# An order of steps for each engine, weights laid out anew, gated values in PSUM and plain float32 first products, with the down-weight butterfly ahead of LN1's second half

## Chip, cores, metric

One Trainium2 chip. The same program runs on all 8 cores; the metric is the device time of the slowest core in microseconds.

## The reference

A macaron block on x of shape (2, 1024, 256), float32, with one set of FFN weights used twice:

```
x = x + 0.5 * ffn(layernorm(x))
x = x + attn(layernorm(x))
x = x + 0.5 * ffn(layernorm(x))

ffn:  x = fwht(x * SU_ug) / 64
      up, gate = x @ W_up.T * (s_up * 64), x @ W_gate.T * (s_gate * 64)     # 256 -> 1024
      x = silu(gate) * up
      x = fwht(x * SU_dp) / 64
      x = x @ W_down.T * (s_down * 64)                                      # 1024 -> 256
attn: q, k, v = x @ Wq.T, ...           # 16 heads of 128
      softmax(clip(q @ k.T / sqrt(128)) + causal mask + alibi) @ v, then Wo
```

`fwht` is the normalized Walsh-Hadamard transform (a butterfly of sums and differences).

## The kernel before

Four cores share a batch row. Each computes the first FFN and LayerNorms for all 1024 tokens of its row, in two groups of 512, and attention and second FFN for its own 256 tokens. Large products keep float32 accuracy by splitting each operand into a high part (fp32r) and a low part: `mm3` issues three fp32r matmuls (HI x HI, HI x LO, LO x HI; L69 to L71). Each product's result is split again: ScalarE copies the high part, VectorE (DVE) subtracts for the low part. Weights are split once by ScalarE and GpSimd (POOL).

First phase, in steps:
- LN1 of tokens in parts 0, 1 (first group) and 2, 3 (second group): statistics and apply on DVE, the power for rstd on POOL, transposes on TensorE (L434), a signed copy (L443, L454), Hadamard products (L483), y in high and low parts (L491, L497).
- Up/gate: block n (0 to 7 for group 0, 8 to 15 for group 1) has 12 matmuls of 512 columns. ScalarE takes silu of the gate (L519), DVE multiplies with up (L530) into SBUF `hid`, ScalarE and DVE split it (L524, L534) into one of four slots `hid_t[n % 4]`.
- Down: block n has 12 matmuls of 256 columns into banks 4 and 5. `fwht` of the hidden values is folded into the down weights: scaled, summed in two butterfly stages by DVE (160 columns) and POOL (96), split, and multiplied with a Hadamard matrix (`fold`, L1014), whose output is signed and split.
- LN2 gives `keys` (transposed) and `value`.
- Attention: the keys aren't projected; "q" and "a" items fold Wq and Wk into the query side (`q_t`, `q_abs`), 12 and 6 matmuls of 128 columns each in quad 0. Units u (4 heads of a group of keys) have scores, bias and maximum (DVE), exp (ScalarE), norm (POOL), transposes ("turn") and a "mix" with the values; z items and `project` give the output.

One list `SCHEDULE` holds all steps in one order; each engine walks it and does its own share, so all engines issue in the same relative order, and SP issues its DMAs at its steps of the list. In it the down weights' scaling and sums stand ahead of ug_splits 2 to 4; blocks 0 to 3 come ahead of down 0 (LEAD is 4), and then each down n stands ahead of block n + 4. ln1_turn 2 follows block 5, had1 2 block 6; ln2_turn 0 and the q items follow blocks 12 and 13, a items stand on either side of block 14. The last four downs are done in halves around scores 0 to 3. `keep_warm` issues idle matmuls behind the second LN2 transposes. Mix (0, 0, 1) stands behind scores 4.

## Time and profile before

| | |
|---|---|
| median of 3 runs | 313.52 us (313.47 to 313.55) |
| span of the profiled execution, slowest core | 312.1 us; its own device time isn't listed, so the median of the runs stands beside it |
| spans of the 8 cores | 307.9 to 312.1 us |
| TensorE busy | 291.5 us, 93% |
| DVE, ScalarE, POOL busy | 187.4, 145.0, 102.8 us |

Busy time is that of the slowest core in one execution. A matmul's length in the timeline holds its latency, so the pace is read from start to start. The granted clock is 1.00 for full speed and 0.50 for half.

### The profile page before, as it was taken

To read this page: it belongs to the slowest core of one execution; us is meant where nothing else is said; L and a number is where in the kernel's file an instruction comes from. 1 tells how busy PE (TensorE), PEld (TensorE's weight loads), DVE (VectorE), ACT (ScalarE), POOL (GpSimd) and SP (SyncE) were. 2 spreads that over 40 slices of the span, in tenths; PEclk is the share of its full clock that TensorE was granted. 3 is DMA by queue.
4 is the path that set the end of the run, shared out by engine and by line. 5 is a ranking of instruction groups with operands and counts; after the bars stand their busy time and mean duration, and the time that the engine had idled before them with its cause. 6 is when DMAs were issued, how large, how long until landed. Compare 5 with 4: busy or idle time off the path is not lost.

```text
span 312.1 us, 4834 instructions; the slowest of 8 cores (307.9 to 312.1 us)
## 1 busy us (share of the span) xinstructions
PE 291.5 (93%) x1824; PEld 258.8 (83%) x1824; DVE 187.4 (60%) x437; ACT 145.0 (46%) x289; POOL 102.8 (33%) x99
## 2 busy tenths in 40 slices
PE   8494799999999999997999999999999999998996
PEld 3383698888888978987988999889987899886896
DVE  4389786435742775776854648638664586316353
ACT  1353444325443437466743646534665265313442
POOL 1499410006160114637225751104547133001000
PEclk9887999999999999997999999999999999999999
DMA  7991006002320000502102330000266000000001
GB/s 155 240 313 41 3 0 271 1 0 73 81 67 2 0 17 10 124 5 87 51 1 67 106 98 2 1 2 26 75 170 235 2 0 2 2 0 0 2 0 36
DMA packets 14183, 18.48 MB, mean 59 GB/s; under 512 B 1104, under 2 KB 13264, under 8 KB 13904
## 3 DMA queue, kind: packets, MB, share of 16 engines
q1 hardware_dynamic: 13584, 17.83, 18.9%
q10 hardware_dynamic: 576, 0.34, 0.6%
q8 instruction: 15, 0.25, 0.4%
q14 instruction: 8, 0.07, 0.1%
HBM read 15.55 MB, written 2.36 MB: 57 GB/s over the span
## 4 chain that ended last, share of the span: by engine, by line
PE 75%; DVE 14%; ACT 4%; DMA 3%; issue 2%; SPq 1%; POOL 1%; POOLq 0%; DVEq 0%
PE bank L69 23%; PE bank L71 22%; PE bank L70 22%; PE bank L903 5%; DMA raw_ug<-in_ug_t 3%; PE bank L483 2%; DVE ffn_hid_t L534 2%; PE bank L1014 1%; DVE ffn_hid L530 1%; DVE p_t L1289 1%; DVE q_abs L658 1%; ACT ffn_hid_t L524 1%; DVE prob L1276 1%; DVE ln_stats L399 1%; POOL ln_rstd L413 1%
## 5 line engine op out<-in xcount | busy, mean ns | idle before, releaser
L838 POOL TENSOR_TENSOR w_split<-w_raw,w_split 128x512 fp32r<-128x512 f32 x32 | 41.3, 1304 | 47.9 <-ACT w_split L1129 47.9
L844 POOL TENSOR_SCALAR prob<-prob,inv_sum 128x128 f32<-128x128 f32 (+7 forms) x32 | 23.9, 747 | 83.8 <-DVE inv_sum L1372 83.7
L69 PE MATMUL bank<-ffn_y_t,w_ug 128*128 128x512 f32 (+1 forms) x100 | 35.8, 358 | 4.4 <-POOL w_ug L816 4.3
L70 PE MATMUL bank<-ffn_y_t,w_ug 128*128 128x512 f32 (+1 forms) x100 | 35.5, 355 | 0.0
L71 PE MATMUL bank<-ffn_y_t,w_ug 128*128 128x512 f32 (+1 forms) x100 | 35.4, 354 | 0.0
L69 PE MATMUL bank<-keys,q_abs 128*128 128x512 f32 (+3 forms) x96 | 33.4, 348 | 0.9 <-DVE minus_max L1276 0.9
L69 PE MATMUL bank<-p_t,value 128*128 128x512 f32 (+1 forms) x96 | 33.4, 348 | 0.6 <-DVE p_t L1289 0.3
L71 PE MATMUL bank<-p_t,value 128*128 128x512 f32 (+1 forms) x96 | 33.3, 347 | 0.0
L70 PE MATMUL bank<-p_t,value 128*128 128x512 f32 (+1 forms) x96 | 33.2, 346 | 0.0
L71 PE MATMUL bank<-keys,q_abs 128*128 128x512 f32 (+3 forms) x96 | 32.9, 342 | 0.0
L70 PE MATMUL bank<-keys,q_abs 128*128 128x512 f32 (+3 forms) x96 | 32.8, 342 | 0.0
L1160 ACT ACTIVATE p_t<-bank 128x512 fp32r<-128x512 f32 (+3 forms) x48 | 21.7, 491 | 19.2 <-PE bank L903 19.1
L1297 DVE TENSOR_TENSOR mixed<-bank,mixed 128x512 fp32r<-128x512 f32 x16 | 11.0, 690 | 32.6 <-ACT mixed L1168 32.6
L530 DVE SCALAR_TENSOR_TENSOR ffn_hid<-bank,vec,ffn_silu 128x512 f32<-128x512 f32 (+1 forms) x24 | 15.8, 660 | 23.1 <-ACT ffn_silu L519 22.9
L1147 ACT ACTIVATE prob<-prob,minus_max 128x128 f32<-128x128 f32 (+7 forms) x32 | 24.8, 776 | 9.9 <-DVE minus_max L1276 9.8
L1289 DVE TENSOR_TENSOR p_t<-bank,p_t 128x512 fp32r<-128x512 f32 (+3 forms) x48 | 25.0, 551 | 4.3 <-ACT p_t L1160 4.3
L524 ACT ACTIVATE ffn_hid_t<-ffn_hid 128x512 fp32r<-128x512 f32 (+1 forms) x24 | 13.5, 562 | 29.4 <-DVE ffn_hid L530 29.4
L1259 DVE TENSOR_SCALAR bank<-bank 128x512 f32<-128x512 f32 (+3 forms) x48 | 25.8, 554 | 0.9 <-PE bank L71 0.6
L534 DVE TENSOR_TENSOR ffn_hid_t<-ffn_hid,ffn_hid_t 128x512 fp32r<-128x512 f32 (+1 forms) x24 | 16.9, 705 | 15.1 <-ACT ffn_hid_t L524 15.1
L69 PEld LDWEIGHTS bank<-ffn_y_t,w_ug 128*128 128x128 f32 x100 | 19.3, 193 | 7.4 <-POOL w_ug L816 4.8
L519 ACT ACTIVATE ffn_silu<-bank,vec 128x512 f32<-128x512 f32 (+1 forms) x24 | 14.8, 617 | 22.8 <-PE bank L71 22.7
L69 PE MATMUL bank<-q_abs,ffn_hid_t 128*128 128x256 f32 x80 | 23.2, 289 | 0.0
(121 smaller groups left out, 761.4 us busy)
## 6 DMA issues: line engine op xcount, KB each, us to landing
w_raw<-in_wq_t SPq DMA_DIRECT2D x8, 256.0 KB, 3.7
w_raw<-in_wk SPq DMA_DIRECT2D x8, 256.0 KB, 2.9
w_dn_spill<-q_abs SPq DMA_DIRECT2D x1, 2048.0 KB, 6.6
w_raw<-in_wv_t SPq DMA_DIRECT2D x8, 256.0 KB, 3.0
w_raw<-in_wo_t SPq DMA_DIRECT2D x8, 256.0 KB, 2.9
q_abs<-w_dn_spill SPq DMA_DIRECT2D x1, 2048.0 KB, 10.6
raw_ug<-in_ug_t SPq DMA_DIRECT2D x4, 256.0 KB, 10.9
raw_dn<-in_dn_t SPq DMA_DIRECT2D x1, 1024.0 KB, 11.8
```

Of the source, the lines that this page charges most:

```text
L69: nc.tensor.matmul(out, lhs[HI], rhs[HI], start=start, stop=False, **kw)
L70: nc.tensor.matmul(out, lhs[HI], rhs[LO], start=False, stop=False, **kw)
L71: return nc.tensor.matmul(out, lhs[LO], rhs[HI], start=False, stop=stop, **kw)
L524: nc.scalar.activation(self.hid_t[:, n % 4, HI, :], self.hid[:, n % 2, :], ACT.Copy)\
L530: nc.vector.scalar_tensor_tensor(self.hid[:, n % 2, :], self.up_ps[n % 2][:, 0:self.tokens], self.vec[:, j:j + 1], self.silu[:, n % 2, :], ...
L534: nc.vector.tensor_tensor(self.hid_t[:, n % 4, LO, :], self.hid[:, n % 2, :], self.hid_t[:, n % 4, HI, :].bitcast(F32), ALU.subtract)\
L838: nc.gpsimd.tensor_tensor(split(*a, LO), w_raw[:, n % RAW, :], split(*a, HI).bitcast(F32), ALU.subtract).then_inc(w_lo, 1)
L844: nc.gpsimd.tensor_scalar(row, row, inv_sum[:, u % KT:u % KT + 1], 1.0, ALU.mult, ALU.mult)\
L1147: nc.scalar.activation(row, row, ACT.Exp, scale=-1.0, bias=minus_max[:, g:g + 1], accum_out=row_sum[:, g:g + 1]).then_inc(exp_done, 1)
L1160: nc.scalar.activation(turned_place(u, n, HI), turn_bank(k)[:, 0:cols] .rearrange("p (t q) -> p t q", q=P), ACT.Copy).then_inc(t_hi, 1)
L1259: nc.vector.tensor_scalar(ps, ps, CLIP, -CLIP, ALU.min, ALU.max).then_inc(clip_done, 1)
L1289: nc.vector.tensor_tensor(turned_place(u, n, LO), turn_bank(k)[:, 0:cols] .rearrange("p (t q) -> p t q", q=P), turned_place(u, n, HI).bitc ...
```

## The change

Each engine gets its own list for the first phase (`first_pe`, `first_act`, `first_dve`, `first_pool`, `first_sp`); from unit 4 on they share one list (`attention`, `ending`). In it, mix (0, 0, 1) is moved ahead of scores 4, and LN3's power is a step of its own.

- Inputs are laid out on the host so that each partition's row of a load is contiguous: x by partition, up and gate interleaved by block (w_ug is now block, chunk, gate or up, column), down, Wq, Wk, Wv, Wo. x comes in three loads instead of five, ug in five loads of 1, 1, 2, 2 and 2 blocks instead of six, identity, Hadamard matrix and vectors in one.
- POOL splits the first two ug loads whole; ScalarE's high parts of the others stand behind blocks 0, 1 and 3.
- The butterfly's sums are on DVE alone, one of four pieces behind each of blocks 1 to 4; the two high parts stand on ScalarE behind block 4; the scaling by ws_dp is moved to the folds' output in PSUM (`fold_scale`), and SU_dp goes into up's scale. Statistics of LN1's second half, the down low part and the applies stand on DVE behind block 5, the transposes on TensorE behind block 6, folds 0 and 1 and the Hadamard behind block 7, folds 2 and 3 behind blocks 8 and 9.
- Downs 0 to 7 all stand behind block 9, downs 8 to 15 in halves behind block 15. Hidden values lie in places of `value` and `keys` besides `hid_t` (12 slots).
- The gated values are written back to the up bank in PSUM; so up waits for the low part of block n - 2, gate for silu of block n - 2.
- Quad 0's q and a items are one plain float32 matmul for each group of three, from raw weights (`first_w`), raw own tokens (`own_raw`) and raw q (`first_q`). The weights q 0, k 0, q 1, k 1 aren't split any more. Their loads and the spill are issued behind fold 3.
- keep_warm 4 is dropped, WARM_UP is 3 instead of 4.

```diff
+def first_pe():
+    out = [("warm_up",), ("ln1_turn", 0), ("ln1_turn", 1), ("had1", 0), ("had1", 1),
+           ("up_gate", 0, 0), ("up_gate", 0, 1)]
+    out += blocks(1, 8, {6: [("ln1_turn", 2)], 7: [("dn_fold", 0), ("dn_fold", 1), ("had1", 2)]}, "up_gate")
+    out += blocks(8, 10, {8: [("dn_fold", 2)], 9: [("dn_fold", 3)]}, "up_gate")
+    out += [("down", n, None) for n in range(JC)]
+    out += blocks(10, BLOCKS, {11: [("ln2_turn", 0)], 12: q_step(0, 0, 0) + q_step(0, 1, 0),
+                               13: a_steps(0, 0, 0) + a_steps(0, 1, 0)}, "up_gate")
+    for n in range(JC, BLOCKS):
+        out += [("down", n, 0)] + {8: [("scores", 0)], 10: [("scores", 1)], 12: [("scores", 2)]}.get(n, [])
+    out += [("scores", 3)]
+    for n in range(JC, BLOCKS):
+        out += [("down", n, 1)] + {9: [("turn", 0)], 11: [("turn", 1)], 13: [("turn", 2)]}.get(n, [])
+    out += [("ln2_turn", 1), ("turn", 3), ("mix", 0, 0, 0), ("mix", 0, 0, 1), ("ln2_turn", 2)]
+    out += q_step(0, 0, 1) + q_step(0, 1, 1) + a_steps(0, 0, 1) + a_steps(0, 1, 1)
+    return out
...
+def first_act():
+    out = [("silu_table",), ("ln1_turn", 0), ("ln1_turn", 1), ("had1", 0), ("had1", 1)]
+    out += blocks(0, BLOCKS, {
+        0: [("ug_hi", 2)], 1: [("ug_hi", 3)], 3: [("ug_hi", 4)],
+        4: [("dn_hi", 0), ("dn_hi", 1)], 6: [("ln1_turn", 2)],
+        7: [("dn_fold", 0), ("dn_fold", 1), ("had1", 2)], 8: [("dn_fold", 2)], 9: [("dn_fold", 3)],
+        11: [("own_raw", 0), ("ln2_turn", 0), ("value", 0)],
+        12: q_step(0, 0, 0) + q_step(0, 1, 0),
+        13: a_steps(0, 0, 0) + a_steps(0, 1, 0), 14: [("weight", "v", 0)], 15: [("weight", "o", 0)],
+    }, "silu", "hid_hi")
+    out += [("exp", 0), ("exp", 1), ("exp", 2), ("exp", 3), ("turn", 0), ("turn", 1), ("turn", 2),
+            ("turn", 3), ("mix", 0, 0, 0), ("mix", 0, 0, 1), ("own_raw", 1), ("ln2_turn", 1)]
+    out += q_step(0, 0, 1) + q_step(0, 1, 1) + a_steps(0, 0, 1) + a_steps(0, 1, 1)
+    out += [("weight", "q", 2), ("weight", "k", 2), ("value", 1), ("weight", "q", 3), ("weight", "k", 3)]
+    return out
...
+def first_dve():
+    out = [("zeros",), ("ln1_stats", 0), ("ln1_stats", 1), ("consts",), ("ln1_apply", 0), ("ln1_apply", 1),
+           ("ln1_turn", 0), ("ln1_turn", 1), ("had1", 0), ("had1", 1)]
+    out += blocks(0, BLOCKS, {
+        1: [("dn_sum", 0)], 2: [("dn_sum", 1)], 3: [("dn_sum", 2)], 4: [("dn_sum", 3)],
+        5: [("ln1_stats", 2), ("ln1_stats", 3), ("dn_lo", 0), ("ln1_apply", 2), ("ln1_apply", 3)],
+        6: [("ln1_turn", 2)],
+        7: [("fold_scale", 0), ("fold_scale", 1), ("fold_lo", 0), ("fold_lo", 1), ("had1", 2)],
+        8: [("fold_scale", 2), ("fold_lo", 2)], 9: [("fold_scale", 3), ("fold_lo", 3),
+        ("finish", 0, 0), ("ln2_stats", 0), ("finish", 0, 1), ("ln2_stats", 1), ("ln2_apply", 0), ("ln2_apply", 1)],
+        11: [("ln2_turn", 0)], 13: a_steps(0, 0, 0) + a_steps(0, 1, 0),
+    }, "hid", "hid_lo")
+    out += [("bias", 0), ("norm", 0), ("bias", 1), ("norm", 1), ("bias", 2), ("finish", 1, 0), ("ln2_stats", 2),
+            ("norm", 2), ("ln2_apply", 2), ("bias", 3), ("norm", 3), ("turn", 0), ("turn", 1), ("turn", 2),
+            ("finish", 1, 1), ("ln2_stats", 3), ("ln2_apply", 3),
+            ("turn", 3), ("mix", 0, 0, 0), ("mix", 0, 0, 1), ("ln2_turn", 1)]
+    return out + a_steps(0, 0, 1) + a_steps(0, 1, 1)
...
+def first_pool():
+    return [("halves",), ("ln1_rstd", 0), ("ln1_rstd", 1), ("ug_hi", 0), ("ug_lo", 0), ("ug_hi", 1), ("ug_lo", 1),
+            ("ug_lo", 2), ("ug_lo", 3), ("ug_lo", 4), ("dn_lo", 1), ("ln1_rstd", 2), ("ln1_rstd", 3),
+            ("ln2_rstd", 0), ("ln2_rstd", 1), ("value", 0), ("weight", "v", 0), ("weight", "o", 0),
+            ("norm", 0), ("norm", 1), ("ln2_rstd", 2), ("norm", 2), ("norm", 3), ("ln2_rstd", 3),
+            ("weight", "q", 2), ("weight", "k", 2), ("value", 1), ("weight", "q", 3), ("weight", "k", 3)]
...
+        for s, (out_ps, read_by, done) in enumerate(((self.gate_ps, self.silu_done, self.gate_done),
+                                                     (self.up_ps, self.lo_done, self.up_done))):
+            if n >= 2 and half != 1:
+                e.wait_ge(read_by, n - 1)
+            for c in range(DC):
+                last = mm3(self.nc, out_ps[n % 2][:, tokens], [self.w_ug[:, w, j, c, s, :] for w in (HI, LO)],
+                           [self.y_t[:, g, w, c, tokens] for w in (HI, LO)], c == 0, c == DC - 1)
+            if half != 0:
+                last.then_inc(done, 1)
+    def act_silu(self, e, n):
+        j = n % JC
+        e.wait_ge(self.gate_done, n + 1)
         if n >= 2:
             e.wait_ge(self.hid_done, n - 1)
-        for out_ps, first_col in ((self.gate_ps, INTER), (self.up_ps, 0)):
-            cols = slice(first_col + j * P, first_col + (j + 1) * P)
-            for c in range(DC):
-                last = mm3(self.nc, out_ps[n % 2][:, tokens],
-                           [self.w_ug[:, w, c, cols] for w in (HI, LO)],
-                           [self.y_t[:, g, w, c, tokens] for w in (HI, LO)], c == 0, c == DC - 1)
-        if half != 0:
-            last.then_inc(self.gu_done, 1)
-    def act_up_gate(self, e, n):
-        nc, j = self.nc, n % JC
-        e.wait_ge(self.gu_done, n + 1)
-        nc.scalar.activation(self.silu[:, n % 2, :], self.gate_ps[n % 2][:, 0:self.tokens], ACT.Silu,
-                             scale=self.vec[:, JC + j:JC + j + 1]).then_inc(self.silu_done, 1)
+        self.nc.scalar.activation(self.silu[:, n % 2, :], self.gate_ps[n % 2][:, 0:self.tokens], ACT.Silu,
+                                  scale=self.vec[:, VEC_GATE + j:VEC_GATE + j + 1]).then_inc(self.silu_done, 1)
+    def dve_hid(self, e, n):
+        j, ps = n % JC, self.up_ps[n % 2][:, 0:self.tokens]
+        e.wait_ge(self.up_done, n + 1)
+        e.wait_ge(self.silu_done, n + 1)
+        self.nc.vector.scalar_tensor_tensor(ps, ps, self.vec[:, VEC_UP + j:VEC_UP + j + 1],
+                                            self.silu[:, n % 2, :], ALU.mult, ALU.mult).then_inc(self.hid_done, 1)
+    def act_hid_hi(self, e, n):
         e.wait_ge(self.hid_done, n + 1)
-        if n >= 4:
-            e.wait_ge(self.down_done, n - 3)
-        nc.scalar.activation(self.hid_t[:, n % 4, HI, :], self.hid[:, n % 2, :], ACT.Copy)\
+        before = self.block_before(n)
+        if before is not None:
+            e.wait_ge(self.down_done, before + 1)
+        self.nc.scalar.activation(self.slots[n][HI], self.up_ps[n % 2][:, 0:self.tokens], ACT.Copy)\
             .then_inc(self.hi_done, 1)
-    def dve_up_gate(self, e, n):
-        nc, j = self.nc, n % JC
-        e.wait_ge(self.silu_done, n + 1)
-        nc.vector.scalar_tensor_tensor(self.hid[:, n % 2, :], self.up_ps[n % 2][:, 0:self.tokens],
-                                       self.vec[:, j:j + 1], self.silu[:, n % 2, :], ALU.mult, ALU.mult)\
-            .then_inc(self.hid_done, 1)
+    def dve_hid_lo(self, e, n):
         e.wait_ge(self.hi_done, n + 1)
-        nc.vector.tensor_tensor(self.hid_t[:, n % 4, LO, :], self.hid[:, n % 2, :],
-                                self.hid_t[:, n % 4, HI, :].bitcast(F32), ALU.subtract)\
-            .then_inc(self.lo_done, 1)
+        self.nc.vector.tensor_tensor(self.slots[n][LO], self.up_ps[n % 2][:, 0:self.tokens],
+                                     self.slots[n][HI].bitcast(F32), ALU.subtract).then_inc(self.lo_done, 1)
...
+        def hidden_places(own):
+            in_value = lambda first: [value[:, w, first:first + 2, :].rearrange("p t d -> p (t d)")
+                                      for w in (HI, LO)]
+            in_keys = lambda c, half: [keys[:, w, c, half * GT:(half + 1) * GT] for w in (HI, LO)]
+            early = [in_value(0), in_value(2), in_keys(0, 0), in_keys(1, 0)]
+            late = [in_value(4), in_value(6), in_keys(0, 1), in_keys(1, 1)]
+            return early + own + late + own
...
+        def dn_sum(engine, piece):
+            h = (4, 4, 2, 2)[piece]
             src, dst = (sum_dn, raw_dn) if h == 2 else (raw_dn, sum_dn)
-            a, b = (x[:, :, cols].rearrange("p (a b k) o -> p a b k o", b=2, k=h) for x in (src, dst))
-            engine.tensor_tensor(b[:, :, 0, :, :], a[:, :, 0, :, :], a[:, :, 1, :, :], ALU.add)
-            return engine.tensor_tensor(b[:, :, 1, :, :], a[:, :, 0, :, :], a[:, :, 1, :, :], ALU.subtract)
+            a, b = (x[:, :, :].rearrange("p (a b k) o -> p a b k o", b=2, k=h) for x in (src, dst))
+            return engine.tensor_tensor(b[:, :, piece % 2, :, :], a[:, :, 0, :, :], a[:, :, 1, :, :],
+                                        ALU.subtract if piece % 2 else ALU.add)
...
+            load_x(0, 0, 2)
+            load_x(1, 2, TT)
+            for n in range(3):
                 load_ug(n)
-            sp.dma_start(raw_dn[:, :, :], dn_t.rearrange("(j p) o -> p j o", p=P)).then_inc(dn_in, 16)
-            for n in range(2, len(UG_CHUNKS)):
-                load_ug(n)
-            sp.dma_start(group_of(xs, 1), group_of(x_v, 1)).then_inc(x_in1, 16)
+            sp.dma_start(raw_dn[:, :, :].rearrange("p j o -> p (j o)"), dn).then_inc(dn_in, 16)
+            load_ug(3)
+            load_x(2, TT, KT)
+            load_ug(4)
+            sp.dma_start(ws_rows[:, :], ws_dp).then_inc(ws_in, 16)
             for n in range(RAW):
                 load_weight(n)
             sp.dma_start(bias[:, :], c_bias).then_inc(bias_in, 16)
-            for kind, *a in SCHEDULE:
-                if kind == "fold_out" and a[0] == JC // 2 - 1:
-                    sp.wait_ge(fold_lo, len(FOLDS))
-                    sp.dma_start(spill, w_dn.bitcast(F32).rearrange("p a j o -> p (a j o)"))\
-                        .then_inc(spilled, 16)
-                elif kind == "weight" and WEIGHTS.index(tuple(a)) + RAW < len(WEIGHTS):
+            sp.wait_ge(fold_lo, len(FOLDS))
+            for n, (kind, pair) in enumerate(FIRST_WEIGHTS):
+                sp.dma_start(raw_weight(kind, pair), w_views[kind][pair]).then_inc(raw_in[n], 16)
+            sp.dma_start(spill, w_dn.bitcast(F32).rearrange("p a j o -> p (a j o)")).then_inc(spilled, 16)
...
+                    if quad == 0 and kind == "a":
+                        at = ab % 2 * D + i * P
+                        last = nc.tensor.matmul(cols, raw_weight(*weight)[:, at:at + P],
+                                                raw_q(ab // 2, part)[:, ab % 2, :], start=True, stop=True)
+                        continue
...
+                        if quad == 0:
+                            last = nc.tensor.matmul(cols, raw_weight(*weight)[:, at:at + DH],
+                                                    own_raw[:, c, part * P:(part + 1) * P],
+                                                    start=(c == 0), stop=(c == DC - 1))
+                            continue
...
-                if n == 4:
-                    pe.wait_ge(x1_done, 2 * G)
-                else:
-                    pe.wait_ge(mix_lo, len(MIXES))
+                pe.wait_ge(mix_lo, len(MIXES))
...
+            def ug_hi_part(n):
                 act.wait_ge(ug_in[n], 16)
-                nc.scalar.activation(ug_place(n, HI), raw_ug[n][:, :, :], ACT.Copy).then_inc(ug_hi, 1)
-            def dn_split(half):
-                act.wait_ge(dve_summed, 1 + len(DN_STAGES))
-                act.wait_ge(pool_summed, 1 + len(DN_STAGES))
+                nc.scalar.activation(ug_place(n, HI), ug_raw(n), ACT.Copy).then_inc(ug_hi_act, 1)
+            def dn_hi_part(half):
+                act.wait_ge(dn_summed, 4)
                 nc.scalar.activation(w_dn[:, HI, dn_half(half), :], raw_dn[:, dn_half(half), :], ACT.Copy)\
                     .then_inc(dn_hi, 1)
             def fold_hi_part(k):
-                act.wait_ge(fold_ps, k + 1)
-                for cols, hi, _, sign in fold_parts(k):
-                    last = nc.scalar.activation(hi, fold_bank(k)[:, cols], ACT.Copy, scale=sign)
-                last.then_inc(fold_hi, 1)
+                act.wait_ge(fold_scaled, k + 1)
+                nc.scalar.activation(fold_pair(k, HI), fold_view(k), ACT.Copy).then_inc(fold_hi, 1)
...
+            def fold_scale(k):
+                dve.wait_ge(fold_ps, k + 1)
+                if k == 0:
+                    dve.wait_ge(ws_in, 16)
+                rows = ws_rows[:, :].unsqueeze(1).broadcast_to([P, 2, D])
+                nc.vector.tensor_tensor(fold_view(k), fold_view(k), rows, ALU.mult).then_inc(fold_scaled, 1)
```

## Rows read from the trace of the kernel before

**Rows 1.** The page: the span.

```profile
span 312.1 us, 4834 instructions; the slowest of 8 cores (307.9 to 312.1 us)
```

**Rows 2.** Windows: busy time per engine, granted TensorE clock (PEclk), DMA share, GB/s.

```profile
14.00:17.00 3.00, 3.00 (x16) 3.00 (x16) 1.62 (x4) 0.86 (x3) 2.02 (x2) 0.50 0.97 250
...
27.00:31.00 4.00, 3.65 (x9) 2.88 (x10) 3.47 (x2) 2.97 (x4) 4.00 (x3) 0.57 0.00 0
...
144.00:148.00 4.00, 4.00 (x25) 4.00 (x24) 1.78 (x6) 2.61 (x7) 3.61 (x3) 0.63 0.23 79
...
17.20:125.00 107.80, 100.51 (x623) 88.53 (x623) 69.81 (x136) 50.03 (x93) 37.34 (x30) 0.98 0.18 60
125.00:312.10 187.10, 179.83 (x1172) 163.40 (x1171) 110.35 (x278) 89.81 (x186) 59.44 (x61) 0.99 0.15 45
```

**Rows 3.** The waits of TensorE, 0 to 150 us.

```profile
PE bank L69 <- POOL w_ug L816: 4.3, 1, 4.3
PE bank L483 <- DVE signed L454: 3.9, 1, 3.9
PE bank L1014 <- DVE q_abs L658: 1.6, 1, 1.6
```

**Rows 4.** Timeline, 5 to 18 us: start, length, instruction.

```profile
8.30 0.63 PE L434 MATMUL bank<-ident,y 128*128 128x128 f32 x4 [0.41 <-DVE y L421]
...
11.28 1.35 ACT L1096 ACTIVATE w_ug<-raw_ug 128x512 fp32r<-128x512 f32 x2 [7.18 <-DMA raw_ug<-in_ug_t]
...
12.54 1.56 ACT L443 ACTIVATE signed<-bank,vec 128x256 fp32r<-128x256 f32 x4
```

**Rows 5.** Groups by line and form, 35 to 130 us.

```profile
L530 DVE SCALAR_TENSOR_TENSOR ffn_hid<-bank,vec,ffn_silu 128x512 f32<-128x512 f32 x14 | 10.5, 749 | 17.7 <-ACT ffn_silu L519 17.6
...
L519 ACT ACTIVATE ffn_silu<-bank,vec 128x512 f32<-128x512 f32 x14 | 9.6, 689 | 17.7 <-PE bank L71 17.6
L524 ACT ACTIVATE ffn_hid_t<-ffn_hid 128x512 fp32r<-128x512 f32 x14 | 8.9, 633 | 16.8 <-DVE ffn_hid L530 16.8
...
L1249 DVE TENSOR_TENSOR q_abs<-bank,q_abs 128x256 fp32r<-128x256 f32 x8 | 3.3, 421 | 2.1 <-ACT q_abs L1140 2.0
...
L452 DVE TENSOR_TENSOR keys<-bank,keys 128x512 fp32r<-128x512 f32 x4 | 2.6, 684 | 0.1
L816 POOL TENSOR_TENSOR w_ug<-raw_ug,w_ug 128x1024 fp32r<-128x1024 f32 x1 | 2.4, 2410 | 3.4 <-ACT w_ug L1096 3.4
...
L1096 ACT ACTIVATE w_ug<-raw_ug 128x1024 fp32r<-128x1024 f32 x1 | 1.0, 1042 | 0.0
```

**Rows 6.** Timeline of TensorE: block borders near 85 us, and plain float32.

```profile
1.44 6.45 PE L993 MATMUL bank<-own_x 128*128 128x512 f32 x8 [1.44 <-DVE own_x L1322]
...
48.69 1.03 PE L434 MATMUL bank<-ident,y 128*128 128x128 f32 x8
...
83.40 0.39 PE L69 MATMUL bank<-ffn_y_t,w_ug 128*128 128x512 f32 x1
...
86.19 0.30 PE L69 MATMUL bank<-keys,w_split 128*128 128x128 f32 x1
...
88.90 0.34 PE L69 MATMUL bank<-q_abs,ffn_hid_t 128*128 128x256 f32 x1
```

**Rows 7.** Timeline: DVE beside a busy POOL.

```profile
27.53 2.67 DVE L534 TENSOR_TENSOR ffn_hid_t<-ffn_hid,ffn_hid_t 128x512 fp32r<-128x512 f32 x1 [0.70 <-ACT ffn_hid_t L524]
...
30.12 3.39 DVE L658 TENSOR_TENSOR q_abs<-raw_dn,q_abs 128x1024 fp32r<-128x1024 f32 x1
```

**Rows 8.** Timeline: DVE's finish, statistics and applies of LN2's first half.

```profile
75.44 1.28 DVE L1238 TENSOR_TENSOR xs<-bank,xs 128x512 f32<-128x512 f32 x2
...
76.64 0.74 DVE L399 BATCH_NORM_STATS2 ln_stats<-xs 128x6 f32<-128x256 f32 x2
...
79.01 0.73 DVE L421 TENSOR_SCALAR y<-xs,ln_mean_var,ln_rstd 128x256 f32<-128x256 f32 x2
...
80.01 0.74 DVE L421 TENSOR_SCALAR y<-xs,ln_mean_var,ln_rstd 128x256 f32<-128x256 f32 x2 [0.27 <-POOL ln_rstd L413]
```

540 lines of the change are left out of this document (252 added, 288 removed).

## Prediction

> **What bounds the kernel now.** Read the page first. The span is 312.1 us [rows 1]; the three runs shown have a median of 313.52, so 1.4 us lie around the span, and I leave them as they are. Time can come from TensorE's idle stretches, its half-clock stretches and its work: behind 17.2 us it is busy 280.3 of 294.9 us [rows 2]. Windows cut at two points of the program show where: before the first up/gate product (17.2 us), from there to the first score of unit 4 (put at 125.0 with mix (0,0,1) moved ahead of it; it costs 1.9 us on either side), and the attention and second FFN behind that [rows 2]. The diff leaves TensorE's order behind 125.0 alone but for that mix. The waits name three large stalls, all ahead of 34 us: 3.9, 4.3 and 1.6 us [rows 3]. Two are followed by half clock: 0.50 in 14 to 17 us, 0.57 in 27 to 31; the 1.6 us stall isn't [rows 2].
>
> **Before, 17.2 to 125.0.** Prices: an up/gate block of 12 products of 512 columns takes 2.79 us (83.40 to 86.19) and 24 of 128 columns 2.71, 0.113 each [rows 6]; a down block of 12 products of 256 is 1.43 (0.119 each). Work: 16 blocks 44.7, 16 downs 22.8, four folds 3.8, transposes of LN1's second half and LN2 2.6, Hadamard 1.9, items 10.7 (96 products), scores 0 to 3 3.8, turns 1.1, two mixes 3.8: 95.2. The stretch is 107.8, so 12.6 are other things: the stalls of 4.3 and 1.6, half clock 1.7 (4 us at 0.57), keep_warm 1.6 (seven at 2.79/12), and 3.4 in small gaps.
>
> **Start.** ScalarE's signed copy starts at 12.54 although TensorE's transposes began at 8.30 [rows 4]: it is queued behind two weight splits, which wait for their DMA until 11.28 and are POOL's work after the change. With the constants now ahead of the LayerNorm applies on DVE (+0.5), transposes start at 8.85 and the copy 0.5 later, at 9.3. That is 3.2 earlier, and the first product starts at 14.0. POOL's own split of the first load (two operations of 512 columns, at most 1.2 each, half of its 2.4 for 1024 [rows 5]) is ready by 13.7. If the Hadamards keep full clock it is 12.9; 14.5 if loads are late. **-3.2**. The relaid, longer DMA rows I price at nothing: behind this load no chain below waits for a DMA, and if a load of 512 KB came late it would cost its lateness.
>
> **First products in float32.** 32 groups of three 128-column products become 32 plain ones. The trace has plain float32 in two places [rows 6]: eight transposes of 128 columns in 1.03 us, some 0.11 each without the last one's tail, and four warm-up products of 512 columns as eight records in 6.45, 0.81 each. So a product is two records. At 0.11 each it is 0.22 instead of 0.34 (3 x 0.113); at 0.20 (a quarter of 0.81) 0.40. I take 0.11: same width, and from the stretch where the other products run at their usual pace: **-3.7**; the other end is +2.0. Splits on ScalarE and POOL for four weights fall out, hidden anyway.
>
> **Up/gate blocks 0 to 7, now without downs between.** Per block DVE and ScalarE do silu 0.69, gating 0.75, high part 0.63, low part 0.68 [rows 5]; the chain from a block's up product to its low part is 2.1 us. The gated values in PSUM cost the engines nothing more by these rows, but an up bank is free only after the low part; with 4.2 us of slack that is hidden while the queues are short.
> (1) The third split (blocks 2, 3) sits on ScalarE behind block 0's high part: block 0 ends at 16.85, high part 18.25, split 1.05, POOL's low part 2.4 [rows 5]: block 2 starts at 21.8, not 19.65. **+2.15**. I take no half clock, 1.6 us being the nearest stall without.
> (2) LN1's second half. TensorE turns it behind block 6, DVE makes it behind block 5. A butterfly piece of 1024 elements is 1.25 us (line through 0.42 for 256 and 0.68 for 512 [rows 5]). From the end of block 3's up product (27.4) DVE's queue runs: 0.4 late; block 3 2.1; piece 2 1.25; block 4 2.1; piece 3 1.25; then ScalarE's two high parts of the down weights, which wait for that piece and stand ahead of silu 5, 2.1, and silu 5 0.7; block 5 2.1; statistics of two parts 2.4 (76.64 to 79.01 [rows 8]); down low part 1.25; first apply 0.75. Sum 16.4: transposes can start at 43.8. TensorE has three blocks, 8.4 us, and is at 35.8. **+8.0**, and half clock behind it as after 3.9 and 4.3, **+1.7**. DVE slows where POOL works beside it on SBUF: 3.39 us for 1024 elements, 2.67 for 512 [rows 7]; with pieces 2 and 3 at 3.4 the stall is 4.3 longer, with TensorE late by more of its own it is 2 shorter.
> By that row a two-input DVE operation loses time beside POOL. The Trainium skill (SBUF — State Buffer, "Who interferes with whom") says the shared port is locked for a whole instruction and the loser waits it out. Here piece 2 would go first and POOL's last split wait for it, 33.1 instead of 32.3, hidden by (2); the sum would not change by a microsecond.
> (3) Block 8 waits for the new y: after the Hadamard DVE still has gating, low part, two fold scalings and two fold low parts. **+2.45**; before, a down stood in this gap.
> The old stalls and their half clock go.
>
> **Downs behind block 9, LN2's first half.** Eight downs in a row need folds that are ready. Finish, statistics and apply take 5.3 us (75.44 to 80.75 [rows 8]) and hide behind blocks 10 and 11 (5.6). Cover of blocks 8 to 15 has gone elsewhere: q items wait for the keys' low part behind DVE's gating of 10 and 11, **+2.0**; items a 2 and 3 need the low parts of a 0 and 1, whose 0.4 and 0.4 on ScalarE and DVE [rows 5] queue behind block 13, with no block between, **+1.65**.
>
> **Tail.** Second halves of eight downs now, with turns between. The last finish, statistics and apply stand on DVE ahead of turn 3's low part, for which both mixes wait: downs end at 116.3, 0.7 + 1.2 + 0.75 (POOL) + 0.75 + 0.7 and gaps later is 120.7; TensorE has 0.9 of transposes. **+3.4**, and half clock, 3.4 being nearest to 3.9, **+1.7**. Keep_warm, which stood here, goes. The second q items wait 0.65, a items 0.5, the first scores of unit 4 0.9: **+2.05**. Small gaps **+1.7**.
>
> **Sum.** After: 14.0 + 91.5 work + 26.8 (2.15 + 8.0 + 1.7 + 2.45 + 2.0 + 1.65 + 3.4 + 1.7 + 2.05 + 1.7) = 132.3 against 125.0. That is -3.2 - 3.7 + 14.2 = +7.3; 312.1 becomes 319.4, the median **320.8 us**. The rest I take as unchanged: its half-clock stretch (0.63 at 144 to 148 [rows 2]) belongs to an order that stays.
>
> **Rivals.**
> A. As above, 317 to 325.
> B. *The LN1 stall isn't there: faster.* Without (2) and its half clock the balance is 7.3 - 9.7 = -2.4, 311.1 us. It turns at a stall of about 2.4 us with the clock held. For it: before, the waits show none of size for LN1's second half [rows 3], and DVE is busy 69.8 of 107.8 us [rows 2]. Against: then downs stood between; now every link is a data dependence or queue order.
> C. *The clock falls more often.* Stalls (1), (3) and the q items, near 2 us: 1.7 each, up to 326. At 144 to 148 it is 0.63 with none of the large stalls before it [rows 2, 3], which speaks for it.
> D. *Float32 products at 0.40.* +5.7, 326.5. For: it is the only true product in the trace; against: it runs in the first 8 us, where no other product shows TensorE's pace.
> E. *It doesn't do what it says:* engines with orders of their own wait at the same semaphores, gains at the start are eaten by one stall of 4 us: 313.5.
>
> **Chances.** A 0.57, a milder A with two of the smaller stalls away (314.5 to 317) 0.08, B 0.18, C 0.10, D 0.03, E 0.04. The range 312.5 to 325.5 holds A, its milder form, E and half of B's edge and of C: 0.8. A's own range is 317 to 325. What a measurement can tell from no change is about 0.2%, 0.6 us: faster 0.18, same 0.04, slower 0.78.
>
> **What would show it.** First up/gate product at 13 to 14.5 us; no TensorE wait for signed of over 1 us; a TensorE wait of 6 to 9 us for y ahead of LN1's second transposes, near 36 to 44, with half clock behind; about 2 us for w_ug ahead of block 2; 3 to 4 us for p_t ahead of the first mix; 128-column float32 records 0.11 apart. It is wrong if the wait for y is under 3 us, or if the attention behind unit 4 changes its length of 187.1 us [rows 2] by over 2.

## The result, and the profile of the changed kernel

The changed kernel takes 329.35 us in the median of four runs (329.15 to 329.70) against 313.5 (313.25 to 313.55): 1.051 times the time before, 95% interval 1.0492 to 1.0527. The forecast was 320.8 with a range of 312.5 to 325.5. Slower was right; the loss is 15.9 us, not 7.3. Ratios and medians here and below are taken over undisturbed executions alone, the ratios against the kernel before on the same chip.

The page's first line, and the spans of the cores.

```profile
span 327.9 us, 4775 instructions; the slowest of 8 cores (321.6 to 327.9 us)
```

```profile
core 0: 322.9 us, clock 0.962
core 1: 321.8 us, clock 0.967
core 2: 321.6 us, clock 0.978
core 3: 325.6 us, clock 0.962
core 4: 325.9 us, clock 0.957
core 5: 322.5 us, clock 0.973
core 6: 326.0 us, clock 0.958
core 7: 327.9 us, clock 0.953
```

Windows of core 7, cut as in [rows 2]: up to the first up/gate product, to the first score of unit 4, and the rest; then stretches of the middle one.

```profile
0.00:17.62 17.62, 10.34 (x30) 6.33 (x31) 8.29 (x25) 4.09 (x9) 5.61 (x11) 0.81 0.87 249
17.62:140.53 122.91, 101.75 (x584) 88.47 (x583) 64.14 (x131) 45.57 (x87) 23.20 (x17) 0.92 0.13 44
140.53:327.90 187.37, 179.61 (x1171) 163.49 (x1171) 110.08 (x277) 90.20 (x189) 62.32 (x63) 0.99 0.15 46
25.60:29.00 3.40, 3.36 (x11) 2.72 (x12) 1.48 (x2) 1.26 (x2) 2.75 (x1) 0.72 0.00 0
...
48.70:52.00 3.30, 3.30 (x12) 2.98 (x13) 2.64 (x6) 1.75 (x3) 0.00 (x0) 0.50 0.00 0
61.20:65.00 3.80, 3.80 (x10) 2.98 (x11) 0.00 (x0) 0.69 (x1) 0.00 (x0) 0.55 0.00 0
```

The rest is what it was, 187.4 against 187.1 us, so the whole loss lies ahead of unit 4: it is reached at 140.5 where it was 125.0 before, and the forecast had it at 132.3. TensorE's waits on core 7, 0 to 160 us, which answer to [rows 3]:

```profile
PE bank L395 <- DVE y L382: 12.8, 3, 7.0
PE bank L51 <- DVE p_t L1340: 3.5, 1, 3.5
PE bank L51 <- DVE ffn_y_t L471: 2.2, 1, 2.2
PE bank L51 <- POOL w_ug L835: 2.1, 1, 2.1
PE bank L964 <- DVE q_abs L1300: 2.1, 2, 1.6
PE bank L975 <- DVE keys L413: 1.8, 1, 1.8
```

These are the stalls of the forecast, one by one: 7.0 us for LN1's second y (8.0 forecast; the other 5.8 us of that line lie ahead of the first product), 3.5 ahead of the mixes (3.4), 2.2 ahead of block 8 (2.45), 2.1 ahead of block 2 (2.15), 1.8 for the q items (2.0), 1.65 for the a items (1.65). So no stall is longer than forecast by more than 0.1 us, and the miss isn't there. What differs is seen by comparing cores. The first up/gate product and unit 4's first score, read from the eight timelines:

| core | 0 | 1 | 2 | 3 | 4 | 5 | 6 | 7 |
|---|---|---|---|---|---|---|---|---|
| first product, us | 14.2 | 14.0 | 17.7 | 18.0 | 17.3 | 18.5 | 16.5 | 17.6 |
| from there to unit 4's first score | 121.1 | 120.5 | 117.8 | 120.3 | 121.0 | 117.8 | 122.3 | 122.9 |

Cores 0 and 1 have the forecast start (14.0), cores 2 and 5 the forecast middle (118.3), and no core has both. Before, the first products stood at 16.4 to 17.2 on all cores.

**The start.** Windows of 2 to 6 us on core 0, then core 3 (the last number is GB/s):

```profile
2.00:6.00 4.00, 3.95 (x6) 1.19 (x4) 0.89 (x4) 0.65 (x2) 0.00 (x0) 1.00 0.92 231
```

```profile
2.00:6.00 4.00, 4.00 (x6) 1.35 (x4) 0.00 (x0) 0.65 (x2) 0.00 (x0) 1.00 0.87 125
```

Core 0 moves 231 GB/s and has x for its first statistics at 5.1 us; core 3 moves 125 and has it at 8.3. Cores 2 to 7 lie between 121 and 148; before, all eight had 173 to 204 in this window. In this stretch the 16 DMA engines are busy either way (0.92 and 0.87).

**The clock.** The same 28 matmuls of the turn's end, the mixes and the transposes behind them, on core 2 and on core 0, both directly behind a wait of 3.5 us:

```profile
124.89:130.00 5.11, 4.48 (x28) 3.98 (x28) 1.11 (x2) 1.64 (x5) 0.00 (x0) 1.00 0.00 0
```

```profile
122.14:129.80 7.66, 7.02 (x28) 6.22 (x29) 1.13 (x2) 1.66 (x5) 0.00 (x0) 0.64 0.00 0
```

5.1 us at the full clock (2.4 GHz), 7.7 where the granted clock is 0.64 on the mean. Core 7 lies 5.1 us over core 2, and all of it is such stretches: 1.2 in blocks 2 to 6, 0.75 behind the wait for y (there the clock fell on core 2 too, but came back sooner), 1.6 in block 8, 1.5 in the mixes. The first and the third of these stretches on core 2, at the full clock:

```profile
25.60:32.00 6.40, 6.33 (x27) 5.18 (x28) 4.07 (x6) 2.59 (x4) 3.11 (x2) 1.00 0.01 3
...
59.20:63.20 4.00, 3.93 (x21) 3.41 (x22) 0.78 (x2) 0.74 (x2) 0.00 (x0) 1.00 0.00 0
```

Over the eight cores, the clock fell in the 7.0 us wait for y on all, behind the 3.5 us wait on six (not on 2 and 5), behind the 2.1 us wait on two (6 and 7) and behind the 2.2 us wait on core 7 alone.

**Butterfly beside POOL.** VectorE's third piece (piece 2 of the prediction, which counts from 0), then POOL's splits:

```profile
35.11 1.22 DVE L660 TENSOR_TENSOR raw_dn<-sum_dn 128x1024 f32<-128x1024 f32 x1
```

```profile
23.24 2.35 POOL L835 TENSOR_TENSOR w_ug<-raw_ug,w_ug 128x1024 fp32r<-128x1024 f32 x1 [7.69 <-ACT w_ug L1123]
...
35.50 3.09 POOL L835 TENSOR_TENSOR w_ug<-raw_ug,w_ug 128x1024 fp32r<-128x1024 f32 x1 [6.18 <-ACT w_ug L1123]
```

The piece began first and keeps its 1.22 us; POOL's split takes 3.09 instead of 2.35 and is the one that waits. That is what the Trainium skill's rule (SBUF — State Buffer, "Who interferes with whom": one owner of the shared port for a whole instruction) made of it in the prediction, and by that rule, the trace agrees.

### The profile page after: what moved, and what is told of

Its sections match the earlier page's. It is cut to its first block, busy times and chain, and to the rows that moved or that the text cites. A ratio compares the mean times of both kernels' runs of the same rounds, so it can differ in the third digit from the quotient of the medians.

```text
span 327.9 us, 4775 instructions; the slowest of 8 cores (321.6 to 327.9 us)
## 1 busy us (share of the span) xinstructions
PE 291.7 (89%) x1783; PEld 258.3 (79%) x1783; DVE 182.5 (56%) x433; ACT 139.9 (43%) x282; POOL 91.1 (28%) x91
## 3 DMA queue, kind: packets, MB, share of 16 engines
q1 hardware_dynamic: 7152, 17.96, 17.3%
## 4 chain that ended last, share of the span: by engine, by line
PE 72%; DVE 15%; ACT 4%; DMA 3%; issue 3%; POOL 2%; POOLq 0%; DVEq 0%; ACTq 0%
PE bank L51 21%; PE bank L52 20%; PE bank L53 20%; PE bank L922 5%; DMA xs<-in_x 2%; DVE ln_stats L360 2%; DVE bank L502 2%; DVE y L382 2%; PE bank L975 1%; PE bank L457 1%; PE bank L395 1%; DVE p_t L1340 1%; DVE prob L1327 1%; PE bank L964 1%; DVE xs L1289 1%
## 5 line engine op out<-in xcount | busy, mean ns | idle before, releaser
L851 POOL TENSOR_TENSOR w_split<-w_raw,w_split 128x512 fp32r<-128x512 f32 x28 | 35.8, 1291 | 42.6 <-ACT w_split L1164 42.6
L51 PE MATMUL bank<-ffn_y_t,w_ug 128*128 128x512 f32 (+1 forms) x100 | 38.0, 380 | 4.5 <-DVE ffn_y_t L471 2.2
L51 PE MATMUL bank<-p_t,value 128*128 128x512 f32 (+1 forms) x96 | 34.1, 355 | 3.9 <-DVE p_t L1340 3.8
L52 PE MATMUL bank<-ffn_y_t,w_ug 128*128 128x512 f32 (+1 forms) x100 | 36.9, 369 | 0.0
L53 PE MATMUL bank<-ffn_y_t,w_ug 128*128 128x512 f32 (+1 forms) x100 | 36.6, 366 | 0.0
L53 PE MATMUL bank<-p_t,value 128*128 128x512 f32 (+1 forms) x96 | 33.9, 353 | 0.0
L52 PE MATMUL bank<-p_t,value 128*128 128x512 f32 (+1 forms) x96 | 33.9, 353 | 0.0
L1186 ACT ACTIVATE prob<-prob,minus_max 128x128 f32<-128x128 f32 (+7 forms) x32 | 24.7, 772 | 15.9 <-DVE minus_max L1327 15.9
L502 DVE SCALAR_TENSOR_TENSOR bank<-bank,consts,ffn_silu 128x512 f32<-128x512 f32 (+1 forms) x24 | 16.1, 669 | 26.3 <-PE bank L53 19.6
L374 POOL TENSOR_TENSOR ln_rstd<-ln_var,minus_half 128x2 f32<-128x2 f32 (+1 forms) x10 | 8.0, 797 | 78.5 <-DVE ln_var L367 78.5
L51 PEld LDWEIGHTS bank<-ffn_y_t,w_ug 128*128 128x128 f32 x100 | 20.0, 200 | 9.1 <-DVE ffn_y_t L471 3.2
L494 ACT ACTIVATE ffn_silu<-bank,consts 128x512 f32<-128x512 f32 (+1 forms) x24 | 14.8, 615 | 24.3 <-PE bank L53 24.3
L1207 ACT ACTIVATE mixed<-bank 128x512 fp32r<-128x512 f32 x16 | 9.6, 599 | 35.4 <-PE bank L53 35.4
L51 PEld LDWEIGHTS bank<-p_t,value 128*128 128x128 f32 x96 | 18.6, 194 | 6.7 <-issue 4.4
```

Of the source, the lines that this page charges most:

```text
L51: nc.tensor.matmul(out, lhs[HI], rhs[HI], start=start, stop=False, **kw)
L52: nc.tensor.matmul(out, lhs[HI], rhs[LO], start=False, stop=False, **kw)
L53: return nc.tensor.matmul(out, lhs[LO], rhs[HI], start=False, stop=stop, **kw)
L494: self.nc.scalar.activation(self.silu[:, n % 2, :], self.gate_ps[n % 2][:, 0:self.tokens], ACT.Silu, scale=self.vec[:, VEC_GATE + j:VEC_GA ...
L502: self.nc.vector.scalar_tensor_tensor(ps, ps, self.vec[:, VEC_UP + j:VEC_UP + j + 1], self.silu[:, n % 2, :], ALU.mult, ALU.mult).then_inc ...
L851: nc.gpsimd.tensor_tensor(split(*a, LO), w_raw[:, n % RAW, :], split(*a, HI).bitcast(F32), ALU.subtract).then_inc(w_lo, 1)
```

## The experiments

The theory after the result: (a) the start is late because of how x comes in, (b) TensorE's clock falls behind waits of about 2 us on some cores and the slowest core collects them, (c) the forecast stalls are VectorE's and ScalarE's queue order, and cost what they measure. Inside (a) three explanations compete: the shape of the loads, the length or layout of the rows, and transfers in flight beside x. Against (b): the stretches at half clock cost nothing of their own, because the other engines' chains take as long at any clock. Against (c): the new arrangement itself, with the downs behind block 9, costs.

**x alone** (`e1`), SyncE lets the two x loads land first:

```diff
             load_x(1, 2, TT)
+            sp.wait_ge(x_in[1], 16)
             for n in range(3):
```

> The changed kernel, but SP waits for x's second load (tiles 2 and 3) before it issues the first ug load. Theory (the loads behind x take its bandwidth, because fewer and longer descriptors let SP issue all of them within 11 us instead of stalling at the fourth ug load): x's first two loads land by 5 and 6 us on every core, the first up/gate product starts near 14.0 to 14.5 on every core instead of 14.0 to 18.5, unless ug itself now is late; the time falls by 3 to 4 us from 329.35, to about 326. Rival (the shape of x's loads, two tiles of 2 KB rows each, is what is slow): first statistics still at 6 to 8 us, 329.

Measured: 1.0426 (1.0388 to 1.0464), 327.1 us; first products at 13.9 to 16.2. So the load is late partly from company, but alone x still comes late: the first statistics begin at 5.3 to 7.1 us.

**x tile by tile** (`e2`):

```diff
-            load_x(0, 0, 2)
-            load_x(1, 2, TT)
+            load_x(0, 0, 1)
+            load_x(0, 1, 2)
+            load_x(1, 2, 3)
+            load_x(1, 3, 4)
```

> The changed kernel, but x's first four tiles are four loads again (1 KB rows), with the ug loads issued right behind them. Theory (competition from the loads behind): tiles 0 and 1 still land late on most cores, first product 15 to 18, time within 1.5 us of 329.35. Rival (shape of x's loads): statistics of part 0 at 5 us as before the change, first product 14.2, 326.

Measured: 1.0517 (1.0481 to 1.0554), 329.4 us, first products at 14.2 to 18.3. Taking x in one load a tile, with pieces of 1 KB instead of 2, doesn't bring it earlier.

**Products into unread banks** (`e3`):

```diff
-    out += blocks(1, 8, {6: [("ln1_turn", 2)], ...
+    out += blocks(1, 8, {1: [("filler", 6, 8)], 6: [("filler", 6, 28), ("ln1_turn", 2)], ...
```

> The changed kernel with idle matmuls (high Hadamard part times the first block's up and gate weights, into bank 6) in two stalls: 8 behind block 1, 28 behind block 6 ahead of LN1's second transposes. Theory (the half clock behind these stalls is caused by TensorE's idleness and costs 2.1 and 1.7 us): clock 1.00 from 25 to 55 us, 329.35 becomes 325.5 to 326.5. Rival (what falls is tied to the engines' chains, which take as long at any clock, since blocks 3 to 6 only feed DVE): blocks 2 to 6 run at full clock but the wait for y grows by as much; gain 1.7 or less, 327.6 or more.

Measured: 1.0501 (1.0457 to 1.0544), 329.0 us, short of the 325.5 to 326.5 expected. The clock is the full one on all eight cores through blocks 2 to 6, here core 4 (48 products in 11.43 us):

```profile
26.17:37.60 11.43, 11.43 (x48) 8.93 (x48) 7.75 (x10) 5.19 (x8) 5.87 (x2) 1.00 0.01 1
```

but on five cores it fell behind the next wait, 2.2 us ahead of block 8, and the run gained under a microsecond. Up to there the half clock had its price: block 8 starts 40.0 to 40.8 us behind the first product, where it was 41.5 to 43.6 in the changed kernel. But of the middle, 120.5 us in the mean of the cores, only 1.1 are gone.

**A third group of fillers, ahead of block 8** (`e11`: eight more products on TensorE behind the second Hadamard, into a gate bank that ScalarE has read):

> Products into unread banks during the three waits of the first blocks: 8 behind block 1, 28 ahead of the transposes of y, 8 ahead of block 8. The waits stay as long; only TensorE isn't still. If the half clock behind the 2.2 us waits is the part of the loss that differs from core to core, no core runs blocks 2 to 6 or block 8 at half clock, the time from the first product to unit 4's first score is 117 to 118 us on all eight cores (117.8 to 122.9 in the changed kernel, 117.8 to 121.5 with the first two groups alone), and the run is 326.5 to 328 us. The rival: the products push the blocks behind them, or the clock falls all the same: 118.5 to 121 us, and 328.5 to 330 us in all.

Measured: 1.0403 (1.038 to 1.0426), 326.6 us, 2.7 us under the changed kernel. The middle is 117.8 to 118.4 us on six cores and 119.6 and 120.3 on two. No block 2 to 8 runs at half clock any more; but on six cores the clock falls behind the 1.8 us wait for `keys`, where in the changed kernel it held on all eight, here core 6:

```profile
85.00:97.00 12.00, 8.52 (x42) 7.08 (x41) 5.47 (x10) 6.52 (x14) 2.36 (x1) 0.86 0.00 0
```

A fall kept away from one wait often comes at a later one. The mean over the cores goes from 120.5 to 118.5 with waits as long as before, so the spread between the cores is the clock's; the 117 to 118 us expected on all eight cores were missed on four, and none lies under 117.8.

**LN1's second half ahead of the butterfly** (`e4`; TensorE's, ScalarE's and POOL's lists follow):

```diff
-        1: [("dn_sum", 0)], 2: [("dn_sum", 1)], 3: [("dn_sum", 2)], 4: [("dn_sum", 3)],
-        5: [("ln1_stats", 2), ("ln1_stats", 3), ("dn_lo", 0), ("ln1_apply", 2), ("ln1_apply", 3)],
-        6: [("ln1_turn", 2)],
+        1: [("dn_sum", 0)], 2: [("ln1_stats", 2), ("ln1_stats", 3)], 3: [("ln1_apply", 2), ("ln1_apply", 3)],
+        4: [("dn_sum", 1)], 5: [("ln1_turn", 2), ("dn_sum", 2)], 6: [("had1", 2), ("dn_sum", 3)],
+        7: [("dn_lo", 0)],
```

> The changed kernel with LN1's second half ahead of most of the butterfly: statistics on DVE behind block 2, applies behind block 3, transposes behind block 5, Hadamard behind block 6; butterfly pieces behind blocks 1, 4, 5, 6, down high parts behind block 7, folds 0 and 1 behind block 8, 2 and 3 behind block 9. Theory (the place of the butterfly makes the 7.0 us wait for y and the 2.2 us one ahead of block 8, and half clock after each): both waits and 3.5 us of half clock go, a wait of 1 to 3 us for the down parts or fold parts comes ahead of the folds or downs: -9 to -12, 317 to 320. Rival (DVE's queue is full from block 1 to the folds, so the wait only moves): a wait of 6 us or more ahead of folds 0 or 2, time 325 or more.

Measured: 1.0344 (1.0287 to 1.04), 324.0 us, the middle 114.0 to 116.6. Waits of core 4:

```profile
PE bank L457 <- DVE signed L415: 2.1, 1, 2.1
...
PE bank L395 <- DVE y L382: 1.1, 1, 1.1
```

The 7.0 and 2.2 us waits are gone and 3.2 us of these stand there, with 0.9 us more for the down weights' low part; behind the 2.1 us wait for `signed` the clock falls on all eight cores. It brings 5.4 us of the run, short of the 9 to 12 expected.

**Turn 3 ahead of the last normalisation** (`e5`):

```diff
-            ("finish", 1, 1), ("ln2_stats", 3), ("ln2_apply", 3),
-            ("turn", 3), ("mix", 0, 0, 0), ...
+            ("finish", 1, 1), ("turn", 3), ("ln2_stats", 3), ("ln2_apply", 3),
+            ("mix", 0, 0, 0), ...
```

> Undoes one step of the tail: turn 3 of the first units stands ahead of the second transposes on TensorE, its low part ahead of the last normalisation on VectorE, and the transposes go between the two mixes. If the 3.5 us wait of the first mix is VectorE's queue (the last sums of x1, the statistics and the applies ahead of the low part of turn 3), the low part is ready 2.0 to 3.0 us earlier: the wait falls from 3.5 to 0.5 to 1.5 us, the half clock behind it (1.7 us) goes too, the time from the first up/gate product to unit 4's first score falls from 117.8 to 122.9 (by core, in the changed kernel) by 3 to 4.5 us, and the run is 325 to 327 us against the changed kernel's 329.4. The rival: the transposes of y then wait instead, or own_raw and the q items behind them, and the run stays at 328 to 330.

Measured: 1.0391 (1.0358 to 1.0424), 326.0 us; on every core:

```profile
PE bank L51 <- DVE p_t L1340: 1.5, 1, 1.5
```

Two of the 3.5 us go, and behind the 1.5 us that are left the clock holds on all eight cores (middle 115.7 to 119.5).

**The weight splits a block earlier** (`e6`):

```diff
-    out = [("silu_table",), ("ln1_turn", 0), ("ln1_turn", 1), ("had1", 0), ("had1", 1)]
+    out = [("silu_table",), ("ln1_turn", 0), ("ln1_turn", 1), ("had1", 0), ("had1", 1), ("ug_hi", 2)]
...
-        0: [("ug_hi", 2)], 1: [("ug_hi", 3)], 3: [("ug_hi", 4)],
+        0: [("ug_hi", 3)], 2: [("ug_hi", 4)],
```

> Moves ScalarE's three high splits of the up/gate weights one block earlier (the first ahead of block 0's silu). If block 2 waits 2.15 us only because its low split starts when ScalarE has come to the high one behind block 0, the wait falls under 0.6 us on every core, and with it the half clock that follows it on some cores (2.1 us on the slowest): the time from the first product to unit 4's first score is 115.5 to 118.5 us on all cores, and the run 325 to 327 us. The rival: the hidden blocks of 0 and 1 are late instead, as ScalarE is a split behind, or VectorE, which shares with the low splits, slows them: block 2 starts where it did, and the run is 328 to 330 us.

Measured: 1.0441 (1.0402 to 1.0481), 327.1 us (326.7 to 329.0), the middle 118.7 to 120.1, above the 115.5 to 118.5 expected. The wait for w_ug is gone from every core, and the next one has grown from 7.0 to

```profile
PE bank L395 <- DVE y L382: 8.3, 1, 8.3
```

TensorE reaches the wait earlier and waits longer: 1.3 of the 2.1 us won ahead of the wait are given back in it. No core runs blocks 2 to 6 at half clock any more, but behind the 2.2 us wait ahead of block 8 the clock now falls on five cores.

**All of it** (`e7`: x alone, splits early, LN1 first with its signed copies behind block 4, `ln2_turn` 0 on ScalarE and VectorE a block earlier, the second a items behind block 14, turn 3 first), and the same without x alone (`e8`):

> All causes taken away at once: x loaded alone, the splits a block earlier, the second half of LN1 ahead of the butterfly with its low parts ahead of block 5's, the transposes of y for the q items and the a items each a block earlier or apart, and the turn ahead of the last normalisation. If the loss is the sum of these waits and of the half clock behind them, the time from first product to unit 4's first score falls from 117.8 to 122.9 us to 102 to 108, the first product stands at 14 to 16 us, the rest stays 187.4: 306 to 312 us, at or below the kernel before (313.5). The rival: the order itself costs (VectorE is the bound while the downs lie behind block 9), the waits move on to the next operand and the run is 315 to 320 us.

> The same without the wait that loads x alone: it prices the start inside the best order. If the loads that compete with x cost 2 to 3 us of the whole, as when this was changed alone (327.3 against 329.4), this is 2 to 3 us above the one with x alone: 308 to 315 us. The rival: an earlier start only lengthens the wait for the weights' splits behind it, and the two agree within 0.7 us.

Measured: 0.9927 (0.9894 to 0.996), 311.9 us, the middle 104.0 to 106.8; and 0.9988 (0.995 to 1.0026), 312.3 us, without x alone. So the downs behind block 9 aren't what made the kernel slower: with them there still, it is 0.7% under the kernel before. Whether they cost anything by themselves wasn't measured. It isn't shown that the stalls simply add up: `e1`, `e4`, `e5` and `e6` took 4.4% of the time before one by one, all of it together 5.8%, and the moves that only this run has (transposes for the q items, a items) were never run alone.

**VectorE's extra work where it waits** (`e9`: the order of `e7`, and besides what is shown, ScalarE's high parts of the down weights a block earlier, `own_raw` and the second transposes ahead of the second mix's evictions, and POOL's power for LN1 ahead of its last low split). In each block VectorE stands 0.67 us between the gated product and the low part, waiting for ScalarE:

```diff
-        out += [(kind, n) for kind in kinds] + extra.get(n, [])
+        out += [(kinds[0], n)] + mid.get(n, []) + [(kind, n) for kind in kinds[1:]] + extra.get(n, [])
...
+    }, "hid", "hid_lo", mid={1: [("ln1_stats", 2)], 2: [("ln1_stats", 3)], 3: [("dn_sum", 0)],
+                            4: [("dn_sum", 1)], 5: [("dn_sum", 2)], 6: [("dn_sum", 3)]})
```

> The combined order, and VectorE's extra pieces put where it waits for ScalarE: between the gated product and the low part of a block instead of behind both (the statistics in blocks 1 and 2, the four butterfly pieces in 3 to 6), and own_raw and the second transposes ahead of the second mix's evictions. If VectorE's queue is what is left (waits of 2.1 us for keys, 2.7 us for the down weights' low part, 0.65 us for own_raw; it stands 0.67 us a block for ScalarE's high part), these fall by 3 to 4.5 us: first product to unit 4's first score in 101 to 103 us against 104.0 to 106.8, and the run 306.5 to 309 us, 0.98 to 0.985 of the kernel before. The rival: each low part is now later by a piece, and the bank that it frees makes TensorE wait as long: 310 to 312 us as in the combined order before.

Measured: 0.9743 (0.9722 to 0.9764), 306.1 us. TensorE's wait for the down weights' low part falls from 2.7 to 1.45 us and the one of 1.8 to 2.4 us in block 5 to under 0.8, and the clock falls behind no wait of the middle on any core, where in `e7` it fell on seven. VectorE runs without a gap in the stretch below, and the middle of core 7 is 100.7 us at the full clock:

```profile
35.63 0.75 DVE L502 SCALAR_TENSOR_TENSOR bank<-bank,consts,ffn_silu 128x512 f32<-128x512 f32 x1
36.29 1.22 DVE L660 TENSOR_TENSOR raw_dn<-sum_dn 128x1024 f32<-128x1024 f32 x1
37.42 0.68 DVE L515 TENSOR_TENSOR ffn_hid_t<-bank,ffn_hid_t 128x512 fp32r<-128x512 f32 x1
38.02 0.75 DVE L502 SCALAR_TENSOR_TENSOR bank<-bank,consts,ffn_silu 128x512 f32<-128x512 f32 x1
```

```profile
14.97:115.68 100.71, 94.00 (x585) 82.51 (x583) 63.95 (x131) 44.76 (x87) 20.94 (x17) 1.00 0.21 76
```

**Short weight rows** (`e10`): the up/gate and down loads in pieces of 1 KB a row.

> The changed kernel with its relaid loads cut into pieces of 1 KB a row (24 issues for the up/gate and the down weights instead of 6), all else as in the changed kernel. Theory of long rows: x waits in the queues behind weight rows of 2 to 8 KB; with short ones x is complete at about 7 us on every core and the first product stands at 14 to 15 us: 326.5 to 328 us if nothing behind is late. Theory of bytes in flight: x shares the memory with whatever is issued behind it, whatever its rows; the first product stays at 14 to 18.5 us by core and the run at 328.5 to 330.5 us, or above, as SyncE now issues four times as many transfers and the last weights come later.

Measured: 1.0511 (1.0481 to 1.0541), 330.3 us, first products at 15.5 to 18.8: the length of the weights' rows isn't it.

**x in its old layout** (`e12`), its loads and their order kept:

```diff
-            x_v = x.rearrange("p (t d) -> p t d", d=D)
+            x_v = x.rearrange("(t p) d -> p t d", p=P)
```

> The changed kernel with x stored as before the change: each tile one close stretch of memory, its rows 1 KB apart, not 8 KB. All loads and their order stay. If the relaid x is what makes x late, its first load lands at 4 to 5 us on all cores, 3 us earlier than the slowest in the changed kernel (8.3), the first up/gate product is at 14.0 to 15.0 us on all eight (14.0 to 18.5 now), and the run is 326.5 to 328 us. The rival: it is the weights' rows, or the bytes in flight, and x is late as before: first product 14 to 18.5 us, 328.5 to 330 us.

Measured: 1.0427 (1.0407 to 1.0446), 327.0 us, first products at 13.6 to 15.8. Window of core 3, and x's first loads on core 7, in the changed kernel and in this one (KB each, median us from issue to landing):

```profile
2.00:6.00 4.00, 3.95 (x6) 1.20 (x4) 0.51 (x2) 0.67 (x2) 0.00 (x0) 1.00 0.84 220
```

```profile
xs<-in_x SPq DMA_DIRECT2D x2, 256.0 KB, 7.8
```

```profile
xs<-in_x SPq DMA_DIRECT2D x2, 256.0 KB, 3.8
```

The same bytes in the same order: 220 GB/s instead of 125, 3.8 us instead of 7.8. Over the eight cores the landing takes 3.8 to 5.7 us here, 4.6 to 7.8 in the changed kernel and 4.7 to 6.5 with x alone. In the old layout the pieces are 1 KB instead of 2 as well; but in `e2` they were 1 KB too, in rows 8 KB apart, and x was late. So the distance between the rows is the larger part of the late start; the first products still spread a little wider than the 14.0 to 15.0 expected.

**The weights in close stretches too** (`e13`), and the best order with the old x, with and without x alone (`e14`, `e15`):

> The same, and the up/gate weights stored load by load, so that each load reads one close stretch (the down weights' load does so already). The rows in the on-chip memory and the packets stay as long. If the distance of the rows in memory sets the rate, the rate at 2 to 6 us rises from 121 to 148 GB/s on the late cores to 180 or more, the first product stands at 14.0 to 14.5 us on every core and the run is 326 to 327.5 us, 1 us below the one with x alone relaid back. The rival: with weights that come faster beside it, x is as late as in the changed kernel and the run stays at 328.5 to 330 us.

> The best order so far (306.1 us) with x in its old layout and still loaded alone. If the layout of x costs time by itself, x lands 1 to 2 us earlier, the first up/gate product stands at 12.5 to 14 us instead of 14.4 to 16.1, and the run is 304 to 305.5 us. The rival: ahead of the first product stands the split of the first weights, which now wait for x; then it stays at 306.

> The best order with x and the weights in close stretches and without the wait that loads x alone. If close stretches make that wait needless, the first product stands at 13 to 14.5 us and the run is 303.5 to 305.5 us, equal to or below the one with the wait. The rival: bytes in flight delay x whatever their layout, the first product spreads over 14 to 17 us again, and the run is 306.5 to 308 us.

Measured: 1.0413 (1.0391 to 1.0436), 326.8 us, for the first, no more than x by itself; its first products are at 14.0 to 15.4. The best order with x plain and alone is the fastest of all: 0.9687 (0.9667 to 0.9707), 303.9 us, first products at 12.1 to 14.4. Without the wait 0.9729 (0.971 to 0.9749).

**Both causes away** (`e16`: `e12` with the fillers of `e11`), and **the relaid x in the kernel before** (`e17`):

> The changed kernel with x in its old layout and the products that fill the three waits of the first blocks. If the two causes are the whole miss, the first product stands at 13.6 to 15.8 us and unit 4's first score 117.8 to 118.5 us behind it on most cores, and the run is 321.5 to 324.5 us against the forecast 320.8, the rest being the falls behind later waits of about 2 us on a core or two. The rival: a third cause, and the run stays at 325 us or above.

> The kernel before with only x stored as in the changed kernel, rows of one tile 8 KB apart. There the first product waits for ScalarE's queue of weight splits, which stand until 11.3 us, while TensorE's transposes begin at 8.3. If the layout costs x 1.5 to 3 us, the transposes come at 9.5 to 11 us and the first product 0 to 1.5 us later than 16.4 to 17.2: 313.5 to 315.5 us, 1.000 to 1.006. The rival: the layout only hurts beside the relaid weights, and the run is within 0.2% of the kernel before with x as early as there.

Measured: 1.0328 (1.0303 to 1.0352), 323.8 us; first products 12.0 to 15.3, the middle 118.1 to 119.6. And 1.0093 (1.0061 to 1.0126) for the kernel before with the relaid x: its first products spread from 14.6 to 19.9, where they stood at 16.4 to 17.2. That is more than the 1.000 to 1.006 expected; x's layout by itself costs 2.9 us there (four executions, 315.7 to 318.0 us).

## Why the prediction was wrong

Its direction and its stalls were right; two steps failed, and one agreement was partly luck.

- **"The relaid, longer DMA rows I price at nothing: behind this load no chain below waits for a DMA."** This step failed. The start's chain begins with a DMA, x's, and x was relaid as well. I took its landing from the kernel before. It costs six cores 2.5 to 4.5 us (first product at 16.5 to 18.5 instead of 14.0), and the old layout alone gives 2.4 us back. My 14.5 "if loads are late" was too narrow.
- **"I take no half clock, 1.6 us being the nearest stall without"**, and the same for block 8. This step failed on some cores, and the slowest core decides. Rival C had the right mechanism (0.10, up to 326). Core 7 lost 1.2 us in blocks 2 to 6 and 1.6 in block 8, which the sum put at nothing, and 5.1 us in all to stretches that core 2 didn't have, though its waits were as long to 0.05 us; the step took one outcome per wait where eight cores each draw one.
- *Luck*: cores 2 and 5 lie at the forecast's 118.3 (117.8), but not for its reasons. The clock fell once in their middle, where the sum has two falls of 1.7; the waits of core 2 that the sum names come to 20.4 us instead of 21.7; and what is left, the work and the small gaps, took some 2.5 us more than forecast (an estimate from the same rows, 0.74 of it a wait for a turn's low part that the sum doesn't name).
- *Start otherwise*: the earlier copy and split hold; 14.2 and 14.0 on the two cores where x was early.
- *Float32 first products*: 16 records in 93.00 to 94.80, 0.11 each, as forecast. Rival D is out.

```profile
93.00 2.05 PE L975 MATMUL bank<-own_raw,first_w 128*128 128x128 f32 x16 [1.83 <-DVE keys L413]
94.80 0.48 PE L51 MATMUL bank<-ffn_y_t,w_ug 128*128 128x512 f32 x1
```

- *(1), (2), (3), q and a items, tail*: forecast 2.15, 8.0, 2.45, 2.0, 1.65, 3.4, 0.65, 0.5, 0.9; measured 2.1, 7.0, 2.2, 1.8, 1.65, 3.5, 0.65, 0.49, 0.93.
- *Rival B* (no LN1 stall) and *E* are out by the 7.0 us wait.
- *The rest unchanged*: 186.1 to 187.6 us against 187.1.

The sum over the forecast on core 7 is 8.2 us (140.5 against 132.3): 3.6 of start and 4.6 of middle (122.9 against 118.3). Taking both causes away leaves 323.8 against 320.8. In the profiled execution of that run the slowest core reaches unit 4 at 134.0 us against the forecast 132.3; up to 1.3 us of start, and on two cores a fall behind the wait for `keys`, are left in that, and they weren't taken further. The fillers also keep the clock up behind the wait for y, where the sum has a fall of 1.7, so the agreement is a little less close than it looks.

## What to carry to other kernels

On eight cores forecast each stall's consequence as a spread, and let the slowest core have the bad draws: two identical waits gave 5.1 and 7.7 us for the same work. A load that the first chain waits for has to be priced with its layout in memory, not only its bytes and its place in the queue. When one engine's queue sets a wait, look first for the gaps in which it stands for another engine: new orders and x loaded alone took this kernel from 1.051 to 0.993 of the time before, moving the same instructions into the gaps (with a few smaller moves) to 0.974, and the old layout of x to 0.969.

## What the runs showed of the hardware

- With x in rows 8 KB apart, 2 KB a piece, a core's transfers of 2 to 6 us ran at 121 to 148 GB/s on six cores and at 231 and 241 on two, all eight loading; with its rows 1 KB apart at 179 to 271, with the same loads behind it. Why rows that lie close come faster, and why two cores were spared, wasn't found. Transfers beside x matter less: on core 7 x lands in 7.8 us, alone in 5.5, with close rows in 3.8.
- The granted clock fell on two of eight cores behind a wait of 2.1 us, on one behind 2.2, on six behind 3.5, and with idle time filled by products it fell later, on six of eight behind a wait of 1.8 us that had been harmless (`e11`; two of eight in `e16`).
- VectorE waits out POOL too: in `e7` an operation on two columns, 0.17 us elsewhere, took 1.76 and ended with POOL's split (27.93 to 30.34):

```profile
28.60 1.76 DVE L367 TENSOR_SCALAR ln_var<-ln_mean_var 128x2 f32<-128x2 f32 x1
```

```profile
27.93 2.41 POOL L836 TENSOR_TENSOR w_ug<-raw_ug,w_ug 128x1024 fp32r<-128x1024 f32 x1 [3.77 <-ACT w_ug L1124]
```
